# First experts: results scattered to their tokens by index while later experts run, then loaded densely

**Trace summary.** How to read it: one execution, slowest core, us unless ns; L and a number is a source line. 1 busy time by engine, 2 the same in 40 slices (tenths; PEclk the granted TensorE clock), 3 DMA queues, 4 the chain that set the end, 5 groups by cost and what they waited for, 6 DMA issues and landing times. The chain is left out here.

```text
span 2045.6 us, 27253 instructions
## 1 busy us (share of the span) xinstructions
PE 1601.9 (78%) x9845; PEld 929.2 (45%) x9867; DVE 1385.0 (68%) x1748; ACT 1225.9 (60%) x2266; POOL 508.6 (25%) x348
## 2 busy tenths in 40 slices
PE   6655889898875357798467888888887749999997
PEld 2222444444434223795133333333332338888886
DVE  4885898888955652574268877777875248766665
ACT  5765888898940011233262676776777518888885
POOL 0222887878830037004700000000000000000000
PEclk8886999999995579899685999999999959999999
DMA  3114555555512011453336101101100014111100
GB/s 98 66 66 141 206 183 201 182 202 180 195 46 103 0 39 52 118 156 76 53 87 209 33 17 33 33 18 33 33 18 2 0 58 150 42 52 52 43 20 41
DMA packets 88478, 170.83 MB, mean 84 GB/s; under 512 B 15003, under 2 KB 44956, under 8 KB 87196
## 3 DMA queue, kind: packets, MB, share of 16 engines
q1 hardware_dynamic: 82212, 160.40, 24.5%
q0 software_dynamic: 6144, 8.82, 2.1%
HBM read 130.28 MB, written 38.40 MB: 82 GB/s over the span
## 5 line engine op out<-in xcount | busy, mean ns | idle before, releaser
L1734 ACT ACTIVATE attn_prob<-attn_p_s 128x512 f32<-128x512 f32 (+3 forms) x768 | 334.1, 489 | 178.6 <-PE attn_p_s L1602 104.9
L1798 DVE TENSOR_REDUCE attn_mx<-attn_p_m 128x2 f32<-128x1024 f32 (+2 forms) x320 | 345.6, 1114 | 81.2 <-PE attn_p_m L1630 41.2
L668 POOL TENSOR_TENSOR scan_hc<-scan_h,scan_c_bc 128x1024 f32<-128x1024 f32 x128 | 299.1, 2360 | 92.7 <-DVE scan_h L641 92.3
L641 DVE TENSOR_TENSOR_SCAN scan_h<-scan_decay,scan_p_b 128x1024 f32<-128x1024 f32 x128 | 284.3, 2269 | 3.7 <-POOL scan_hc L668 3.7
L547 PE MATMUL scan_p_y<-scan_hc,main_ident 128*128 128x512 f32 x512 | 252.8, 617 | 40.6 <-POOL scan_hc L668 29.9
L2137 DVE TENSOR_TENSOR experts_gl<-experts_g,experts_gh 128x1024 fp32r<-128x1024 f32 x128 | 156.5, 1223 | 102.7 <-ACT experts_gh L2115 102.6
L587 ACT ACTIVATE scan_dub_t<-scan_du_t,scan_b_t 128x128 f32<-128x128 f32 x640 | 195.3, 389 | 40.3 <-PE scan_p_b L514 40.1
L2111 ACT ACTIVATE experts_g<-experts_p_h,later_b 128x1024 f32<-128x1024 f32 x128 | 143.4, 1120 | 70.5 <-PE experts_p_h L2083 70.5
L1649 PE MATMUL attn_p_s<-attn_qs,attn_ks 51*128 51x512 bf16 (+3 forms) x768 | 131.3, 339 | 61.6 <-ACT attn_prob L1734 60.1
L1823 POOL DMA_DIRECT2D attn_qs<-attn_mt x64 | 35.8, 564 | 514.5 <-DVE attn_mt L1785 514.5
L1666 PE MATMUL attn_p_o<-attn_prob,attn_vp 128*9 128x512 f32 (+3 forms) x1536 | 162.4, 497 | 0.0
(11 more groups left out here) (291 smaller groups left out, 2979.1 us busy)
## 6 DMA issues: line engine op xcount, KB each, us to landing
scan_c_bc<-bc_scratch SPq DMA_DIRECT2D x128, 512.0 KB, 4.0
experts_share<-wt_scratch SPq DMA_DIRECT2D x32, 512.0 KB, 3.8
kx_scratch<-attn_parts SPq DMA_DIRECT2D x24, 256.0 KB, 6.2
qx_scratch<-attn_parts SPq DMA_DIRECT2D x24, 256.0 KB, 5.9
attn_ks<-kx_scratch SPq DMA_DIRECT2D x32, 192.0 KB, 4.1
attn_qs<-qx_scratch SPq DMA_DIRECT2D x64, 96.0 KB, 4.1
slots_scratch<-router_zeros SPq DMA_DIRECT2D x10, 512.0 KB
experts_xr<-slots_scratch SPq DMA_DIRECT2D x16, 320.0 KB, 3.2
```

Source lines behind the costliest of these rows:

```text
L641: dve.tensor_tensor_scan(h[:, n % SLOTS], decay[:, n % DECAYS], p_b[:, slot], 0.0, ALU.mult, ALU.add).then_inc(s_scan, 1)
L668: pool.tensor_tensor(hc[:, n % SLOTS], h[:, n % SLOTS], c_bc[:, n % CRING], ALU.mult).then_inc(s_hc, 1)
L1734: act.activation(prob[:, n % RING, h, 0:CH - q0], p_s[:, e % 3, 0:CH - q0], ACT.Exp, scale=SCALE).then_inc(s_exp, 1)
L1798: dve.tensor_reduce(mx[:, c, :, pairs[0]:pairs[0] + n, qt:qt + 1], p_m[:, x, :, 0:n * wd].rearrange("p g (h w) -> p g h w", h=n), AX.X, AL ...
```

**Starting point.**

| quantity | before |
|---|---|
| time, median of 3 runs | 2043.66 us (2042.52 to 2044.18) |
| profiled execution: its own time, its span | 2047.49 us, 2045.6 us |
| PE (TensorE) busy | 1601.9 us (78%) |
| DVE (VectorE) busy | 1385.0 us (68%) |
| ACT (ScalarE) busy | 1225.9 us (60%) |
| POOL (GpSimd) busy | 508.6 us (25%) |
| DMA | 170.83 MB, mean 84 GB/s |
| ACT in the first experts, 860 to 920 us | 23.73 us busy |
| granted TensorE clock, 980 to 1020 us | 0.67 |

**Task.**

```python
match = topi == gid
assigned = match.any(-1)
w_tok = jnp.sum(jnp.where(match, weights, 0.0), -1)
wm = jnp.where(assigned, w_tok, -jnp.inf)
vals, idx = jax.lax.top_k(wm, capacity)
valid = assigned[idx]
xs = flat[idx]
y = _swiglu(xs, w1, w3, w2) * jnp.where(valid, vals, 0.0)[:, None]
...
out = jnp.zeros_like(flat).at[idxs.reshape(-1)].add(ys.reshape(-1, Dx))
shared = jax.vmap(lambda w1, w3, w2: _swiglu(flat, w1, w3, w2))(sw1, sw3, sw2)
out = out + shared.mean(0)
```

**Patch.** The rows that go to the slots get four more numbers each (ROW = 132), two of which are used: the row of the result array that the result belongs to, and the routing weight. ScalarE multiplies by that weight while it copies an expert's result out of PSUM, one copy per tile. GpSimd sends each tile of 128 results by an indirect transfer to row k * 4096 + token of the result array, while later experts run. Empty slots carry the number of a row that nobody reads. At the end 16 dense loads fetch the two rows of each token, and VectorE adds them. The router now also fills 4 MB of the result array with zeros and all slots with 132-number rows, and its two memsets and number copies run on GpSimd. Seven shared chunks in place of six run before the experts. Slots are loaded into a ring of four, results lie in a ring of two experts, and the loops over experts are unrolled. In the scan stage `CRING // 2` became `CRING - BATCH`; with CRING = 8 and BATCH = 4 both are 4.

```diff
@@ -678,7 +678,9 @@
 CAP = -(-TOK * TOPK * 5 // (EXP0 * 4))
 NSLOT = EXP0 * CAP
 OCT = 8
-ZROWS = 8
+ROW = D + 4
+DEST, SHARE = D, D + 1
+FILLS = NSLOT // P
 FILL = -2.0 ** 127
 
...
             @block.sync
             def _(sp):
-                sp.wait_ge(s_zero, 1)
-                for n in range(NSLOT // (P * ZROWS)):
-                    sp.dma_start(scratch["slots"][n * P * ZROWS:(n + 1) * P * ZROWS].rearrange("(p r) d -> p r d", r=ZROWS),
-                                 zeros[:]).then_inc(s_fill, 16)
-                sp.dma_start(scratch["y"][NSLOT:NSLOT + 1], zeros[0:1, 0]).then_inc(s_fill, 16)
-                sp.wait_ge(s_fill, 16 * (NSLOT // (P * ZROWS) + 1))
+                sp.wait_ge(s_zero, 2)
+                PIECES = 4
+                piece = FILLS // PIECES
+                by_slot = scratch["slots"][0:NSLOT].rearrange("(p r) d -> p r d", r=FILLS)
+                by_row = scratch["y"][0:TOPK * TOK].rearrange("(p r) d -> p r d", p=P)
+                for n in range(PIECES):
+                    part_of = slice(n * piece, (n + 1) * piece)
+                    sp.dma_start(by_slot[:, part_of], fill[:, part_of]).then_inc(s_fill, 16)
+                for n in range(PIECES):
+                    rows_of = slice(n * TOPK * NT // PIECES, (n + 1) * TOPK * NT // PIECES)
+                    sp.dma_start(by_row[:, rows_of], fill[:, rows_of, 0:D]).then_inc(s_fill, 16)
+                sp.wait_ge(s_fill, 16 * 2 * PIECES)
...
                     act.wait_ge(s_turn, c + 1)
-                    act.activation(rows[:, c * (CH // P):(c + 1) * (CH // P)], p_x[:, c % 2], ACT.Copy).then_inc(s_row, 1)
+                    if c == 0:
+                        act.wait_ge(s_dest, 1)
+                    for k in range(TOPK):
+                        ins = act.activation(rows[:, k, c * (CH // P):(c + 1) * (CH // P), 0:D], p_x[:, c % 2], ACT.Copy)
+                    ins.then_inc(s_row, 1)
...
-                    step(dve.tensor_reduce(weight[:, k], by_expert(tot[:]), AX.X, ALU.add))
-
-                    step(dve.tensor_scalar(off[:], kept[:], -float(NSLOT), float(NSLOT), ALU.mult, ALU.add))
-                    step(dve.tensor_tensor(get[:, k], slot[:], off[:], ALU.add))
+                    if k == 0:
+                        dve.wait_ge(s_dest, 2)
+                    step(dve.tensor_reduce(rows[:, k, :, SHARE], by_expert(tot[:]), AX.X, ALU.add))
                     step(dve.tensor_scalar(kept[:], kept[:], -1.0, 1.0, ALU.mult, ALU.add))
                     step(dve.tensor_tensor(off[:], kept[:], spare[:, k], ALU.mult))
                     step(dve.tensor_tensor(put[:, k], slot[:], off[:], ALU.add))
 
-
-def experts0(nc, xT, lnT, rows, weight, put, get, const, w, scratch):
-
-
-
-
+            @block.gpsimd
+            def _(pool):
+                pool.memset(rows[:, :, :, D:ROW], 0.0).then_inc(s_dest, 1)
+                pool.memset(fill[:], 0.0).then_inc(s_zero, 1)
+                pool.wait_ge(s_zero, 1)
+                pool.tensor_copy(fill[:, :, DEST].bitcast(U32), const["nowhere"][:]).then_inc(s_zero, 1)
+                pool.wait_ge(s_dest, 1)
+                pool.tensor_copy(rows[:, :, :, DEST].bitcast(U32), const["dest"][:]).then_inc(s_dest, 1)
...
-    EARLY = 6
+    EARLY = 7
+    XRING = 4
+    YRING = 2
+    Q = CAP // P
+    C4 = CH // P
     with Phase(nc, "experts") as ph:
         ident = const["ident"]
         ws = const["shared"]
         wts = ph.sb("wts", [P, 2, 3 * HID0])
-        xr = ph.sb("xr", [P, 2, CAP // P, D])
+        xr = ph.sb("xr", [P, XRING, Q, ROW])
...
-        yr = ph.sb("yr", [P, 2, CH // P, D])
-        mine = ph.sb("mine", [P, TOPK, NT, D])
-        second = ph.sb("second", [P, NT, D])
+        yr = ph.sb("yr", [P, YRING, Q, D])
+        mine = rows[:, :, :, 0:D]
...
-                def load_slots(e, s):
-                    slots = scratch["slots"][0:NSLOT].rearrange("(e q p) d -> e p q d", p=P, e=EXP0)
-                    sp.dma_start(xr[:, s], slots[bass.ds(e, 1)].rearrange("o p q d -> (o p) q d")).then_inc(s_xr[s], 16)
...
-                def store(e, c):
-                    sp.wait_ge(s_yr, e * 2 + c + 1)
-                    rows_of = scratch["y"][0:NSLOT].rearrange("(e q p) d -> e p q d", p=P, e=EXP0)
-                    sp.dma_start(rows_of[bass.ds(e, 1), :, FIRST[c]:FIRST[c] + TILES[c]].rearrange("o p q d -> (o p) q d"),
-                                 yr[:, c, 0:TILES[c]]).then_inc(s_yst[c], 16)
...
+                def load_slots(e):
+                    if e >= XRING:
+                        sp.wait_ge(s_back[e % YRING], 16 * Q * ((e - XRING) // YRING + 1))
+                    slots = scratch["slots"][e * CAP:(e + 1) * CAP].rearrange("(q p) d -> p q d", p=P)
+                    sp.dma_start(xr[:, e % XRING], slots).then_inc(s_xr[e % XRING], 16)
...
+                for r in range(YRING):
+                    sp.wait_ge(s_back[r], 16 * Q * (EXP0 // YRING))
+                for c in range(NCH):
+                    for k in range(TOPK):
+                        src = scratch["y"][k * TOK + c * CH:k * TOK + (c + 1) * CH].rearrange("(t p) d -> p t d", p=P)
+                        sp.dma_start(mine[:, k, c * C4:(c + 1) * C4], src).then_inc(s_get[c], 16)
...
-                def copy_rows(i, v):
-                    s, c = v // 2, v % 2
-                    act.wait_ge(s_y, i * 4 + v + 1)
-                    if started(i, 2 - v):
-                        act.wait_ge(s_yst[c], (i * 2 + s) * 16)
-                    act.activation(yr[:, c, 0:TILES[c]], p_y[:, c, 0:TILES[c]], ACT.Copy).then_inc(s_yr, 1)
...
+                def weigh_rows(n):
+                    e, c = n // 2, n % 2
+                    act.wait_ge(s_y, n + 1)
+                    if e >= YRING and c == 0:
+                        act.wait_ge(s_back[e % YRING], 16 * Q * (e // YRING))
+                    for t in range(TILES[c]):
+                        q = FIRST[c] + t
+                        ins = act.activation(yr[:, e % YRING, q], p_y[:, c, t], ACT.Copy,
+                                             scale=xr[:, e % XRING, q, SHARE:SHARE + 1])
+                    ins.then_inc(s_yr, 1)
...
-                    if c < NCH:
-                        act.wait_ge(s_get[c], 16 * TOPK * (CH // P))
-                        for t in range(c * (CH // P), (c + 1) * (CH // P)):
-                            ins = act.activation(second[:, t], mine[:, 1, t], ACT.Copy, scale=weight[:, 1, t:t + 1])
-                        ins.then_inc(s_sc, 1)
...
+                def both(c):
+                    dve.wait_ge(s_get[c], 16 * TOPK)
+                    first, second = (mine[:, k, c * C4:(c + 1) * C4] for k in range(TOPK))
+                    dve.tensor_tensor(first, first, second, ALU.add).then_inc(s_acc, 1)
...
@@ -1372,11 +1358,7 @@
                 norm.set_eps(dve)
                 for c in range(NCH + 1):
                     if c < NCH:
-                        dve.wait_ge(s_sc, c + 1)
-                        for t in range(c * (CH // P), (c + 1) * (CH // P)):
-                            ins = dve.scalar_tensor_tensor(mine[:, 0, t], mine[:, 0, t], weight[:, 0, t:t + 1], second[:, t],
-                                                           ALU.mult, ALU.add)
-                        ins.then_inc(s_acc, 1)
+                        both(c)
                     if c:
...
@@ -1388,14 +1370,15 @@
                 for t in range(NT):
                     for k in range(TOPK):
                         pool.indirect_dma_start(scratch["slots"], bass.IndirectOffsetOnAxis(ap=put[:, k, t:t + 1], axis=0),
-                                                rows[:, t], None).then_inc(s_put, 16)
-                for c in range(2):
-                    pool.wait_ge(s_yst[c], 16 * EXP0)
-                for t in range(NT):
-                    for k in range(TOPK):
-                        pool.indirect_dma_start(mine[:, k, t], None, scratch["y"],
-                                                bass.IndirectOffsetOnAxis(ap=get[:, k, t:t + 1], axis=0)).then_inc(s_get[t // (CH // P)], 16)
-
+                                                rows[:, k, t], None).then_inc(s_put, 16)
+                for n in range(U):
+                    e, c = n // 2, n % 2
+                    pool.wait_ge(s_yr, n + 1)
+                    for t in range(TILES[c]):
+                        q = FIRST[c] + t
+                        to = xr[:, e % XRING, q, DEST:DEST + 1].bitcast(mybir.dt.uint32)
+                        pool.indirect_dma_start(scratch["y"], bass.IndirectOffsetOnAxis(ap=to, axis=0),
+                                                yr[:, e % YRING, q], None).then_inc(s_back[e % YRING], 16)
 
 
...
@@ -2306,7 +2289,7 @@
 SCRATCH = {
     "u": ((BATCH, P, NBLK, SEQ), F32), "zs": ((BATCH, P, NBLK, SEQ), F32), "bc": ((BATCH, 2 * STATE, SEQ), F32),
     "kx": ((BATCH, HEADS, 6, DH, SEQ), BF16), "qx": ((BATCH, HEADS, 6, DH, SEQ), BF16),
```

(160 more changed lines are left out.)

88 lines of the change are left out of this document (37 added, 51 removed).

**Estimate beforehand.** Between router and attention it saw waits for GpSimd's one-by-one indirect transfers, with TensorE bounding the experts. 2043.7 - 47 (fetches off the path, chunk loop earlier) - 1 (router) + 2 (added costs) gave about 1997.5 us, range 1986 to 2011.

**After the run.** The edit saved 2.8% of the run time.

| quantity | before | after |
|---|---|---|
| time, median | 2043.09 us (4 runs, 2039.45 to 2044.18) | 1983.72 us (4 runs, 1981.44 to 1986.52) |
| ratio of the times | | 0.9717, 95% interval 0.9698 to 0.9735 |
| profiled execution: its own time, its span | 2047.49 us, 2045.6 us | 1981.44 us, 1979.6 us |
| first slot store issued | 743.2 us | 737.8 us |
| last slot store issued | 823.0 us | 818.2 us |

The change gains 59.4 us by the medians. The two profiled executions differ by 66.0 us of span: 4.8 us up to the last slot store, 58.1 us from there to the last residual addition, and 3.1 us behind it. Repeated runs of the kernel before spread from 2037.53 to 2048.05 us, so a few microseconds of the 66.0 are the choice of the execution. Each stage is therefore compared from its own start.

A forecast was written before the change was run, and what follows sets the result against it.

The forecast's parts named there:

- "4.3 us" per step of the chunk loop: Chunk loop after the experts: 3.6 us residual to residual where no fetch held it, plus 0.7 us for adding two rows.
- the last residual near 983: End of the chunk loop: starting near 952, seven steps put the last residual near 983 instead of 1029.79, 47 us gained.
- may cost 2 us: Expert stage: ScalarE's five weighting copies per expert instead of two, more transfers beside the loads and larger rows, 2 us lost.
- The stores fit beside the experts.: Expert stage: five stores per expert at 1.26 us, 6.3 us against 7.0, so GpSimd keeps up; about 5 us left afterwards.
- The forecast's way to the other side: Expert stage: indirect stores stretch from 1.26 to 2.0 us, 160 us instead of 112; kernel ends near 2046; slower 0.04.
- The seventh early chunk fits into the pause: Before the first expert: the seventh early shared chunk, about 9 us, fits into the 22.93 us for which VectorE idled.
- Removed router steps give 1 us.: Router, ahead of the experts: steps removed from it save 1 us.

**Why the prediction was wrong.**

The main cause of the gain is the one that was forecast: 64 indirect fetches, which GpSimd issued at one per 1.25 us, left the path. With those fetches put back into the changed kernel, and nothing else, the time went from 1983.72 to 2039.36 us, against 2043.40 us for the kernel before. So 55.6 us hang on that one step. What the faster experts and the seventh early chunk give is in these 55.6 us: with the fetches put back, it takes 208.2 us from the last slot store to the last residual addition, and 206.8 us before the change, so neither shows until the fetches are gone.

But 1997.5 us was forecast, in a range from 1986 to 2011, and 1983.7 us was measured. The forecast gain was too small, and two terms of the sum are to blame.

- **"4.3 us" per step of the chunk loop, and so "the last residual near 983".** This was taken from the one step before the change that no fetch held (3.61 us, from 1026.18 to 1029.79) plus 0.7 us for adding the two rows. That step ran with the granted clock at 0.50 (window from 1026 to 1030 us), the lower of the two levels (1.2 GHz), after TensorE had stood idle for 5.25 us until the fetched rows came. After the change the first step is 4.21 us, close to the forecast, with the clock down to 0.50 again (945 to 947 us). The next five are 3.11 us, with the clock at 1.00 (2.4 GHz) and the wait for the mean at 1.22 us in place of 2.32 us, and the last, which has no addition of rows behind it, is 2.50 us. Seven steps take 22.2 us (944.70 to 966.94) instead of 30.1: a miss of 7.9 us, of which the shorter wait is 6.6 us (6 times 1.10). With the fetches put back the clock in their stretch was 0.56, and the wait 2.32 us again. The Trainium skill, "TensorE: Matmul & The Clock Gate", section "What's actually happening", says that an idle TensorE is held at half rate and that activity releases it. By that rule a loop that is freed from a wait also gets a faster clock, and the trace agrees. The duration had been carried from a starved stretch into a dense one.
- **"may cost 2 us" for ScalarE's extra copies, the transfers and the larger rows in the expert stage.** The stage became 4.9 us shorter (112.4 to 107.5 us). A store in SyncE's queue had held up the load of the next weights behind it; the change took the stores out. In the kernel before, with that one load moved ahead of the store and nothing else, the stage took 108.3 us, 4.1 us less, and the period of an expert went from 6.61 to 6.35 us; it is 6.33 us after the change. The two-microsecond cost did not show: ScalarE has 53.90 us busy in 110 us. The forecast had taken the whole stage over 16, 7.0 us, as the time of an expert, and TensorE's 58.20 busy of 60 us as bound by TensorE. With the load moved TensorE is busy 60.00 us of the same 60 us, so the missing 1.8 us were the late weights.

  Of the 0.8 us that remain, about 0.5 us is TensorE's clock at the start of the stage: 2.1 to 4.1 us after the first expert matmul it was granted 0.82 after the change and 0.50 before, and the second cut of weights came 5.96 us after the first slot copy in place of 6.51. Why is open. The shorter pause ahead of the experts, which the seventh early chunk leaves, does not account for it: the changed kernel with the fetches put back has seven early chunks and a pause of 11.40 us too, but its clock was 0.50 there and its stage took 108.0 us, the same as with six early chunks and a pause of 21.58 us.

The two terms are 7.9 and 6.9 us (4.9 + 2). The start of the loop took 1.5 us back: 2.4 us passed from the first addition of the two rows to the first residual addition, 1.10 us of it waiting for the loads, where the forecast left 0.9 us. Counted from the last slot store, the last residual addition was forecast after 162.0 us (983 + 2 - 823.0) and came after 148.7 us, 13.3 us sooner; the time missed by 13.8 us. That the two are so close is partly luck, as the two profiles also differ by 4.8 us up to the last slot store and by 3.1 us behind the last residual addition. The rest of the sum held or missed less:

- **The stores fit beside the experts.** "6.3 us for five stores, under the 7.0 us of an expert" came out only in part. They took 6.4 us (5 times 1.28), and an expert 6.33 us, so the stores are now the slower of the two by a hair: the last one is issued at 935.4 us, some 6 us after ScalarE began its last weighting copy at 929.0. The forecast had about 5 us of drain. The one late shared chunk, whose addition to the residual begins at 941.69 us, hides it. With the fetches put back, where GpSimd is the path, this shows: the first fetch is issued 120.8 us after the last slot store, against 118.9 us before the change, though the experts are faster.
- **The forecast's way to the other side** was that VectorE's work or the loads stretch a store to 2.0 us. The pace is 1.28 us with VectorE busy 74.56 of 110 us, and 1.28 us for the slot stores, where it has little to do (25.09 of 80 us). The Trainium skill, "SBUF — State Buffer", section "SBUF: two separate sides", warns of this mechanism: VectorE's fastest fp32 copies between SBUF tiles keep GpSimd from writing descriptors. In this trace the longest of the 80 stores took 1487 ns and the median 967; among the slot stores, beside which VectorE has far less to do, the longest was 1486 ns in the kernel with the fetches put back. The stores lost nothing to VectorE that can be seen here. VectorE lost a little to them: its 128x512 copy of the weights between SBUF tiles takes at most 0.43 us in the kernel before, and with the fetches put back it took up to 0.66 us, at 909.42, where a store was running from 908.88 to 909.85 us. The period of an expert stayed at 6.33 us.
- **The seventh early chunk fits into the pause** before the experts, and the loop starts when the one left behind ends. Both held: VectorE's idle time there went from 22.93 to 11.96 us. With six early chunks in place of seven, the first addition came 9.3 us later and the last residual 7.3 us later in the trace; the median was 3.5 us higher (1987.25 us), which does not settle its size in the whole time.
- **"Removed router steps give 1 us."** From the last centring of the normalisation ahead of the router to the first slot store it is 135.0 us in the three traces of the changed kernel and its two variants, and 137.6, 137.7 and 136.2 us in those of the kernel before, with the load moved, and with its loops unrolled. So this term lies between 1.2 and 2.7 us. In the two main traces it does not show, as the end of the scan and the normalisation took 28.1 us after the change (574.7 to 602.8) and 25.4 us before (580.2 to 605.6).

What stays open is some 5 us ahead of the change. GpSimd begins the last product of the scan at 574.7 us after the change and at 580.2 us before, in code whose instructions are the same. In the three traces of the changed kernel and its variants it starts at 573.2 to 574.7 us, in the three of the kernel before and its variants at 579.1 to 580.2 us. Some 3.4 of the 5.5 us come in two jumps where TensorE's clock fell in the kernel before and not in the changed one: from 241.5 to 245.5 us it was granted 0.65 against 1.00 in the like window after the change, and from 399 to 403 us 0.59 against 1.00. At the second jump the same four matmuls take 3.37 us at 399.26 in the kernel before and 1.98 us at 395.50 after the change. The other 2.1 us arise before 240 us and were not traced to a cause.

```profile
399.26 3.37 PE L547 MATMUL scan_p_y<-scan_hc,main_ident 128*128 128x512 f32 x4 [2.22 <-POOL scan_hc L668]
```

```profile
395.50 1.98 PE L547 MATMUL scan_p_y<-scan_hc,main_ident 128*128 128x512 f32 x4 [2.22 <-POOL scan_hc L668]
```

Why the clock falls in one program and not in the other was not tested. It may be part of the 4 us by which the kernel with the fetches put back is faster than the kernel before.

**What to carry to other kernels.**

Indirect transfers cost their issue, here 1.25 to 1.28 us for 128 rows wherever they stood: move them beside work that does not need GpSimd, scatter each result as it becomes ready, and leave a dense load for the place where everything waits. A duration read in a starved stretch is not the duration in a dense one; before pricing a loop that is to be freed from a wait, look at the granted clock of the rows. And where loads and stores share one issuing queue, look for loads whose buffer is free but which stand behind a store's wait: moving one load gave 0.25 us per expert. The pieces of a change do not add up one by one: what the seventh early chunk and the faster experts give was hidden as long as the fetches stood on the path.

**What the runs showed that was not expected.**

- The whole fetch of 8192 rows, which took 79 us in 64 indirect transfers, passed in about 14 us as 16 dense loads (issued from 937.7 to 949.4 us), at 290 GB/s in the window from 939 to 953 us. The loop waited 1.10 us for it.
- The issue of an indirect transfer on GpSimd hardly varies: medians from 944 to 967 ns busy and 0.30 us to the next, for fetches and stores, with TensorE, ScalarE and VectorE at work or idle. At 512 or 528 bytes a row, it is the count that matters here.
- Equal code in the scan took 5 us less in the changed kernel and its variants than in the kernel before and its variants, over half of it, in the two main traces, where the clock granted to TensorE fell in one and not in the other. A difference of that size between two profiles says nothing on a change until the stages are compared one by one.
